# Routed feed-forward in eight groups of 256 slots and one of 128, with every group reading copied weights

**Profile.** How to read it: one execution, slowest core, us unless ns; L and a number is a source line. 1 busy time by engine, 2 the same in 40 slices (tenths; PEclk the granted TensorE clock), 3 DMA queues, 4 the chain that set the end, 5 groups by cost and what they waited for, 6 DMA issues and landing times.

```text
span 1077.5 us, 19333 instructions; the slowest of 8 cores (1071.6 to 1077.5 us)
## 1 busy us (share of the span) xinstructions
PE 1036.2 (96%) x6883; PEld 601.9 (56%) x6883; DVE 437.2 (41%) x832; ACT 363.6 (34%) x686; POOL 276.6 (26%) x296
## 2 busy tenths in 40 slices
PE   3889999999999999999999999999999999999994
PEld 1444454555554444444444444688888888844442
DVE  2755766688742221122111111355554544533331
ACT  3755666688741111111011100022222222244251
POOL 1114335664310000010243332010001000067653
PEclk9899999999999999999999999999999999999997
DMA  9671112343019832210343464155465534078532
GB/s 224 208 187 23 20 21 11 14 57 62 1 50 166 137 58 40 40 20 1 108 134 117 141 151 133 59 108 89 90 119 102 89 68 79 4 179 191 185 108 89
DMA packets 34060, 99.22 MB, mean 92 GB/s; under 512 B 8112, under 2 KB 8112, under 8 KB 31280
## 3 DMA queue, kind: packets, MB, share of 16 engines
q0 software_dynamic: 17216, 67.47, 32.1%
q1 hardware_dynamic: 16464, 29.93, 8.6%
q10 hardware_dynamic: 288, 0.58, 0.2%
HBM read 124.99 MB, written 22.05 MB: 136 GB/s over the span
## 4 chain that ended last, share of the span: by engine, by line
PE 92%; DMA 3%; DVE 2%; issue 1%; ACT 1%; DVEq 0%; POOL 0%; SPq 0%; ACTq 0%; POOLq 0%
PE pb L595 12%; PE pb L558 12%; PE pb L568 12%; PE pb L489 10%; PE pb L525 10%; PE pb L338 10%; PE pb L500 9%; PE pb L522 5%; DMA hT<-x 3%; PE pb L344 3%; PE pb L393 2%; PE pb L312 1%; PE pb L414 1%; PE pb L350 1%; PE pb L426 1%
## 5 line engine op out<-in xcount | busy, mean ns | idle before, releaser
L558 PE MATMUL pb<-xr,e 128*128 128x256 bf16 x1008 | 133.6, 273 | 0.9 <-DVE e L868 0.9
L568 PE MATMUL pb<-xr,e 128*128 128x256 bf16 x1008 | 133.6, 273 | 0.0
L338 PE MATMUL pb<-xr,e 128*128 128x512 bf16 x512 | 130.2, 380 | 1.7 <-DVE e L667 1.7
L1016 ACT ACTIVATE hT<-pb 128x256 bf16<-128x256 f32 x126 | 48.4, 384 | 228.1 <-PE pb L558 228.1
L489 PE MATMUL pb<-xr,gur 128*128 128x512 bf16 x512 | 119.8, 379 | 0.5 <-DVE e L700 0.5
L525 PE MATMUL pb<-e,hT 128*128 128x512 bf16 x512 | 115.7, 379 | 0.0
L500 PE MATMUL pb<-xr,gur 128*128 128x512 bf16 x448 | 105.8, 379 | 0.0
L558 PEld LDWEIGHTS pb<-xr,e 128*128 128x128 bf16 x1008 | 98.5, 98 | 12.7 <-issue 1.1
L568 PEld LDWEIGHTS pb<-xr,e 128*128 128x128 bf16 x1008 | 98.6, 98 | 11.4
L1072 POOL TENSOR_TENSOR misc<-misc 128x512 bf16<-128x512 bf16 x64 | 74.2, 1159 | 117.2 <-ACT misc L986 117.1
L835 DVE TENSOR_TENSOR hT<-hT,pb 128x512 bf16<-128x512 bf16 x56 | 38.5, 687 | 151.3 <-PE pb L500 151.3
(11 more groups left out here) (153 smaller groups left out, 1282.6 us busy)
## 6 DMA issues: line engine op xcount, KB each, us to landing
e<-GUr POOLq DMA_DIRECT2D x16, 1024.0 KB, 10.1
gur<-GUs POOLq DMA_DIRECT2D x16, 512.0 KB, 7.0
misc<-x SPq DMA_DIRECT2D x32, 256.0 KB, 3.1
z<-misc SPq DMA_DIRECT2D x32, 256.0 KB, 2.0
hT<-x SPq DMA_DIRECT2D x12, 512.0 KB, 7.1
e<-Wqk POOLq DMA_DIRECT2D x8, 512.0 KB, 7.4
e<-Ds POOLq DMA_DIRECT2D x2, 2048.0 KB, 21.4
e<-Dr POOLq DMA_DIRECT2D x8, 512.0 KB, 10.5
```

The costliest lines, as they stand in the source:

```text
L338: mm = pe.matmul(bank[:], wqk[it % 2][:, 0 if kind == "q" else 1, i, :], xnT[:, i, 512 * n:512 * (n + 1)], start=(i == 0), stop=(i == 7))
L558: mm = pe.matmul(pb[GB[n % 4]][:, 0:GSLOTS], wts[:, 0, td, :], xs(td, GSLOTS * g, GSLOTS * (g + 1)), start=(td == 0), stop=(td == 7))
L568: mm = pe.matmul(pb[UB[n % 4]][:, 0:GSLOTS], wts[:, 1, td, :], xs(td, GSLOTS * g, GSLOTS * (g + 1)), start=(td == 0), stop=(td == 7))
```

**Old kernel.**

- time before, median of 3 (lowest to highest): 1118.94 us (1085.85 to 1236.37)
- the profiled execution's own time: 1079.09 us
- its span, slowest of 8 cores (all cores): 1077.5 us (1071.6 to 1077.5)
- granted TensorE clock, mean of each core: 0.990 to 0.994
- TensorE matmul busy: 1036.2 us, 96%
- VectorE, ScalarE, GpSimd busy: 437.2, 363.6, 276.6 us
- TensorE waits from 600 us to the end: 0.9 us, once
- last matmul ends, last store issued: 1064.1 us, 1066.8 us

**Computes.**

```python
xn = layernorm(x)                                   # x: [2048, 1024] on each core
x + attention(xn) + ffn(xn)                         # attention: window of 128 and one global token, 16 heads

def ffn(flat):                                      # 2 experts, expert width 2048
    logits = flat @ W_router
    hard = one_hot(argmax(logits + router_bias), 2)
    w = where(hard > 0.5, hard + scores - stop_gradient(scores), 0)
    g = silu(einsum('nd,edf->enf', flat, Wg))
    u = einsum('nd,edf->enf', flat, Wu)
    y = einsum('enf,efd->end', g * u, Wd)
    return einsum('ne,end->nd', w, y) + silu(flat @ Sg) * (flat @ Su) @ Sd
```

**Patch.** There are 2176 slots instead of 2304: eight groups of 256 and a ninth of 128, taken in their natural order. A few small VectorE operations more compute the slot numbers: `l0` is the limit of the slots with expert 0's weights, expert 1's tokens count downward from 2047 and those that would fall under the limit, like those of expert 0 beyond it, are moved by an offset. Every group now reads copied weights: VectorE copies for the first eight groups, three groups ahead, with the first three copies made while the shared expert's output stage ends; ScalarE copies for the ninth. In the output stage 34 tiles of 128 slots are left instead of 36, each weight copy is issued ahead of the sum of the same tile, the copy of the first group has a buffer of its own and is made during the up stage, and ScalarE makes both halves of the ninth group's copy. There are six z buffers instead of three and four y buffers instead of three. The second output half's weights are loaded as four pieces ahead of the first store and four behind the second.

```diff
+NS = T + 128
 NTS = NS // 128
-GORDER = [0, NG - 1] + list(range(1, NG - 1))
+NJ = 2 * NTS
+NZ, NY = 6, 4
+LAST_N = 16 * NG - 1
 GB = (5, 0, 1, 2)
 UB = (6, 3, 4, 7)
...
-    hr = [part(hTr, 2 * NS * f, [NS]) for f in range(14)] + [part(a0, 2 * NS * i, [NS]) for i in range(2)]
+    hr = [part(hTr, 2 * NS * f, [NS]) for f in range(15)] + [part(a0, 0, [NS])]
...
-    dsel = [part(xr, 16384 * i, [8192]) for i in range(2)]
-    zrow = [part(misc, 2048 * i, [512], F32) for i in range(3)]
-    yout = [part(misc, 6144 + 2048 * i, [512], F32) for i in range(3)]
+    dsel = [[part(gur, 4608, [4096]), part(a0, 4608, [4096])]] + [
+        [part(xr, 16384 * i, [4096]), part(xr, 16384 * i + 8192, [4096])] for i in range(2)]
+    zrow = [part(misc, 2048 * i, [512], F32) for i in range(NZ)]
+    yout = [part(e0, 2048 * i, [512], F32) for i in range(NY)]
...
     def rn(n):
-        f, i = divmod(n, NG)
-        return f, GORDER[i], f * (NG - 2) + i - 2
+        f, g = divmod(n, NG)
+        return f, slice(GSLOTS * g, min(GSLOTS * (g + 1), NS))
 
     def rj(j):
-        dh, i = divmod(j // 2, NG)
-        return dh, GORDER[i], 2 * GORDER[i] + j % 2, dh * (NG - 2) + i - 2
+        dh, t = divmod(j, NTS)
+        return dh, t, dh * NG + t // 2
+
+    def last_tile(d):
+        dh, g = divmod(d, NG)
+        return NTS * dh + min(2 * g + 1, NTS - 1)
+
+    def down_copy(d):
+        return dsel[0] if d == 0 else dsel[1 + d % 2]
+
+    def down_copy_before(d):
+        return None if d < 3 else last_tile(d - 2)
...
         def routed_up(n):
-            f, g, d = rn(n)
-            if g == 0:
-                pe.wait_ge(raw_in[f % 2].sem, 16 * (f // 2 + 1))
-            if 0 < g < NG - 1:
-                pe.wait_ge(sel_vec.sem, sel_vec.at(d))
-                wts = sel[d % 4]
+            f, cols = rn(n)
+            width = cols.stop - cols.start
+            if n % NG == NG - 1:
+                pe.wait_ge(sel_act.sem, sel_act.at(n))
             else:
-                wts = raw[f % 2][:, 2048 * (g // (NG - 1)):2048 * (g // (NG - 1)) + 2048]
-            wts = wts.rearrange("p (a t c) -> p a t c", a=2, t=8)
+                pe.wait_ge(sel_vec.sem, sel_vec.at(n))
+            wts = sel[n % 4].rearrange("p (a t c) -> p a t c", a=2, t=8)
...
             for td in range(8):
-                mm = pe.matmul(pb[GB[n % 4]][:, 0:GSLOTS], wts[:, 0, td, :], xs(td, GSLOTS * g, GSLOTS * (g + 1)),
+                mm = pe.matmul(pb[GB[n % 4]][:, 0:width], wts[:, 0, td, :], xs(td, cols.start, cols.stop),
                                start=(td == 0), stop=(td == 7))
             mm.then_inc(rg_mm.sem, rg_mm.tick(n))
...
-            if dh == 0 and j % 2 == 0:
-                pe.wait_ge(ru_vec.sem, ru_vec.at(15 * NG + j // 2))
-            if g == 0 and j % 2 == 0:
-                pe.wait_ge(draw_in[dh].sem, 128)
-            if 0 < g < NG - 1 and j % 2 == 0:
+            if t % 2 == 0:
+                if dh == 0:
+                    pe.wait_ge(ru_vec.sem, ru_vec.at(15 * NG + t // 2))
                 pe.wait_ge(dsel_act.sem, dsel_act.at(d))
-                pe.wait_ge(dsel_vec.sem, dsel_vec.at(d))
+                if t < NTS - 1:
+                    pe.wait_ge(dsel_vec.sem, dsel_vec.at(d))
             bank = pb[DB[j % 4]]
             for f in range(16):
-                if 0 < g < NG - 1:
-                    w = dsel[d % 2][:, 512 * f:512 * (f + 1)]
-                else:
-                    lo = 4096 * (f % 8 // 4) + 2048 * (g // (NG - 1)) + 512 * (f % 4)
-                    w = draw[dh][f // 8][:, lo:lo + 512]
+                w = down_copy(d)[f // 8][:, 512 * (f % 8):512 * (f % 8) + 512]
                 mm = pe.matmul(bank[:], hr[f][:, 128 * t:128 * (t + 1)], w, start=(f == 0), stop=(f == 15))
...
-            v.tensor_copy(sloti, slotf[:, 1, :]).then_inc(slot_vec.sem, slot_vec.tick("i"))
-            v.tensor_scalar(out=gsel[:], in0=cst[:, 16:25], scalar1=den0[:, 0:1], scalar2=2048.0,
-                            op0=ALU.is_ge, op1=ALU.mult).then_inc(slot_vec.sem, slot_vec.tick("gsel"))
+            n0, l0 = den0[:, 0:1], cut[:, 9:10]
+            v.tensor_scalar(out=cut[:, 0:8], in0=cst[:, 16:24], scalar1=n0, scalar2=256.0,
+                            op0=ALU.is_le, op1=ALU.mult).then_inc(slot_vec.sem, slot_vec.tick("cuts"))
+            v.wait_ge(slot_vec.sem, slot_vec.at("cuts"))
+            v.reduce_sum(l0, cut[:, 0:8], axis=mybir.AxisListType.X).then_inc(slot_vec.sem, slot_vec.tick("l0"))
+            v.wait_ge(slot_vec.sem, slot_vec.at("l0"))
+            for e in range(NE):
...
+            v.tensor_scalar(out=gsel[:, 0:8], in0=cst[:, 77:85], scalar1=l0, scalar2=2048.0,
+                            op0=ALU.is_ge, op1=ALU.mult)
+            v.tensor_scalar(out=gsel[:, 8:9], in0=l0, scalar1=n0, scalar2=2048.0,
+                            op0=ALU.is_gt, op1=ALU.mult).then_inc(slot_vec.sem, slot_vec.tick("gsel"))
+            v.wait_ge(slot_vec.sem, slot_vec.at("room"))
+            for e in range(NE):
+                side = v.tensor_scalar(out=fix[:, e, :], in0=slotf[:, 1, :], scalar1=l0, scalar2=cut[:, 10 + e:11 + e],
+                                       op0=ALU.is_lt if e else ALU.is_ge, op1=ALU.mult)
...
+            v.tensor_mul(fix[:, 0, :], fix[:, 0, :], h0b)
+            v.tensor_mul(fix[:, 1, :], fix[:, 1, :], rtr[:, 3, :]).then_inc(slot_vec.sem, slot_vec.tick("mine"))
+            v.wait_ge(slot_vec.sem, slot_vec.at("mine"))
+            v.tensor_add(fix[:, 0, :], fix[:, 0, :], fix[:, 1, :]).then_inc(slot_vec.sem, slot_vec.tick("move"))
+            v.wait_ge(slot_vec.sem, slot_vec.at("move"))
+            v.tensor_add(sloti, slotf[:, 1, :], fix[:, 0, :]).then_inc(slot_vec.sem, slot_vec.tick("i"))
...
-        for m in range(32):
+        for m in range(21):
             z_evac(m)
-
         v.wait_ge(slot_vec.sem, slot_vec.at("gsel"))
-        pick = {g: v.value_load(gsel[0:1, g:g + 1]).with_bounds(min_val=0, max_val=2048) for g in range(1, NG - 1)}
-
...
+            elif n == 2:
                 v.wait_ge(d_mm.sem, d_mm.at(31))
-            if d >= 4:
-                n = NG * ((d - 4) // (NG - 2)) + 2 + (d - 4) % (NG - 2)
-                v.wait_ge(ru_mm.sem, ru_mm.at(n))
-            v.tensor_copy(sel[d % 4], raw[f % 2][:, bass.ds(pick[i + 1], 2048)]).then_inc(sel_vec.sem, sel_vec.tick(d))
+            if n >= 4:
+                v.wait_ge(ru_mm.sem, ru_mm.at(n - 4))
+            v.tensor_copy(sel[n % 4], raw[f % 2][:, bass.ds(pick[g], 2048)]).then_inc(sel_vec.sem, sel_vec.tick(n))
...
-            v.tensor_mul(hk, hk, pb[UB[n % 4]][:, 0:GSLOTS]).then_inc(ru_vec.sem, ru_vec.tick(n))
...
+            v.tensor_mul(hk, hk, pb[UB[n % 4]][:, 0:cols.stop - cols.start]).then_inc(ru_vec.sem, ru_vec.tick(n))
...
+            v.wait_ge(rd_mm.sem, rd_mm.at(j))
+            v.wait_ge(zrow_in[j % NZ].sem, 16 * (j // NZ + 1))
...
+        def down_select(d):
+            dh, g = divmod(d, NG)
+            if d == 1:
+                v.wait_ge(ru_mm.sem, ru_mm.at(LAST_N))
+            if g == 0:
+                v.wait_ge(draw_in[dh].sem, 128)
+            if d >= 3:
+                v.wait_ge(rd_mm.sem, rd_mm.at(down_copy_before(d)))
+            v.tensor_copy(by_quarter(down_copy(d)[1]),
+                          by_quarter(draw[dh][1])[:, :, bass.ds(pick[g], 2048)]).then_inc(
+                dsel_vec.sem, dsel_vec.tick(d))
+
+        for m in range(21, 32):
+            z_evac(m)
+            if m >= 29:
+                select(m - 29)
         for n in range(16 * NG):
-            f, g, d = rn(n)
-            while ahead < 16 * (NG - 2) and ahead <= f * (NG - 2) + max(d - f * (NG - 2), 0) + 2:
-                select(ahead)
-                ahead += 1
+            if n + 3 <= LAST_N and (n + 3) % NG < NG - 1:
+                select(n + 3)
+            if n == LAST_N - 8:
+                down_select(0)
             routed_mul(n)
-
...
         down_select(1)
-        for j in range(4 * NG):
+        down_select(2)
+        for j in range(NJ):
+            dh, t, d = rj(j)
+            if j == last_tile(d) and 1 <= d and d + 2 < 2 * NG and (d + 2) % NG < NG - 1:
+                down_select(d + 2)
             y_evac(j)
...
+        s.wait_ge(slot_vec.sem, slot_vec.at("gsel"))
+
+        pick = [s.value_load(gsel[0:1, g:g + 1]).with_bounds(min_val=0, max_val=2048) for g in range(NG)]
+
+        def select(n):
+            f = n // NG
+            s.wait_ge(raw_in[f % 2].sem, 16 * (f // 2 + 1))
+            s.wait_ge(ru_mm.sem, ru_mm.at(n - 4))
+            s.copy(sel[n % 4], raw[f % 2][:, bass.ds(pick[NG - 1], 2048)]).then_inc(sel_act.sem, sel_act.tick(n))
...
+        def down_select(d):
+            dh, g = divmod(d, NG)
+            if d == 1:
+                s.wait_ge(ru_mm.sem, ru_mm.at(LAST_N))
+            if g == 0:
+                s.wait_ge(draw_in[dh].sem, 128)
+            if d >= 3:
+                s.wait_ge(rd_mm.sem, rd_mm.at(down_copy_before(d)))
+            if g == NG - 1:
```

(165 more changed lines are left out.)

**Estimate beforehand.** TensorE was taken to bound the kernel from the routed stage on. Savings of 21.8 us, less 1.5 us for signals and up to 1 us for routing, net about 19.5 us off 1079 us; stated 1063 us, range 1052 to 1095.

**Effect.** The kernel now needs 0.85% less time.

| | before | after |
|---|---|---|
| time, median of 5 (lowest to highest) | 1085.85 us (1078.91 to 1236.37) | 1071.3 us (1067.51 to 1227.37) |
| ratio, 95% interval | | 0.9915 (0.9887 to 0.9944) |
| span of the profiled execution, slowest core | 1077.5 us | 1069.5 us |
| fastest to slowest core in it | 1071.6 to 1077.5 us | 1053.1 to 1069.5 us |

What follows compares the result with a forecast made beforehand.

Steps and rivals of the forecast that it cites:

- Narrower ninth group and early copies: Up stage: 256 matmuls at 128 instead of 256 columns save 13.6 us; early copies remove TensorE's 0.9 us wait.
- Two output tiles fewer, and ScalarE's double copies: Output stage: two tiles fewer save 6.9 us; ScalarE's copies and signals add 0.4 to 0.7 us at three places, 1.5 us.
- One tile of transposes fewer: Transposes on TensorE: one tile falls away, saving 0.45 us.
- Longer routing chain: Routing: the longer chain of small VectorE steps may cost attention up to 1 us.
- All of TensorE's saving lies on the path: Routed stage to the end: TensorE bounds the kernel, so what is taken from it, 21.8 us together, shortens the path.
- a case of all or nothing: Output stage: stores and z fetches queue behind eight weight pieces; if tiles stall past their buffers, some 25 us lost, near 1085 us.
- The sum and the stated time: Whole kernel: net saving about 19.5 us, 1.8% of the profiled 1079 us; stated time 1063 us.

**Why the prediction was half right: the work saved came true, the new order of the transfers took about half of it back.**

The main cause of the outcome: the change is worth some 21 us, and the order in which it issues its transfers takes 12 us of that back on the slowest core. It issues the weights of the second output half in two bursts of four pieces, with stores and z fetches queued behind them, and six z fetches in a row at the start of the up stage. With only these weight pieces and z fetches spread out and all else of the change kept, the kernel took 1058.2 us, ratio 0.9802, against 0.9915 for the change as it is.

- **Narrower ninth group and early copies.** Forecast: 13.6 us from 256 matmuls at 56 ns instead of 109, and 0.9 us of a wait. Measured: the up stage, counted to its last up product, went from 252.7 to 238.0 us on five of the eight cores, 14.7 us. Right. The price came from the transposes of the profile before, which have the same 128 columns.
- **Two output tiles fewer, and ScalarE's double copies.** Forecast: 6.9 us less, and 0.4 to 0.7 us more at each of three places. Measured on cores 0 and 2: 124.8 to 119.5 us and 124.3 to 119.1 us, so 5.2 to 5.3 us less; TensorE waits for ScalarE's copy twice, 0.5 us each. Right, with two places instead of three.
- **One tile of transposes fewer.** Forecast 0.45 us; the matmuls of the shared expert's output stage, among which they stand, went from 172.2 to 171.8 us. Right.
- **Longer routing chain.** Forecast up to 1 us in the attention. Not seen: the stretch with the query and key projections takes 237.7 to 241.3 us by core before and 238.7 to 241.3 us after, and the up stage begins at 681.1 to 687.0 us before and at 680.8 to 686.4 us after.
- **All of TensorE's saving lies on the path.** This is the step that failed. The prediction saw that stores and z fetches would queue behind the eight pieces, but named it only as a case of all or nothing, 25 us and a time near 1085 us, and gave it nothing in the sum. In the one profiled execution of the change it happens on every core, in part. A store behind four pieces lands after 19 to 22 us (on the four cores whose landings are recorded) instead of 3 to 8 us, and VectorE stands 9 to 14 us for its y buffer on every core. TensorE's four result banks and the copies made ahead absorb most of that: there TensorE itself stands still for at most 0.5 us on cores 0 and 2 and for 1.8 to 4.8 us on the others; cores 5 and 7 lose as much again and more later in the stage. In all, the output stage is 2 us over the 34 tiles' 117.3 us on the best core, about half of it ScalarE's double copies, and 13 to 15 us on the worst two. Evidence: the pieces spread brought all cores to 118.9 to 120.2 us; eight y buffers with the pieces as they were brought seven cores to 118.8 to 119.7 us although the stores landed later still; and the kernel before, with the bursts alone, lost 1.2%.
- **The sum and the stated time.** 1079 us less the net of 19.5 us is 1059.5 us, and the prediction states 1063 us; no term of it stands for the 3.5 us between. With the transfers spread the kernel took 1058.2 us, so it is the sum that came true there.
- **One number for eight cores.** The sum was made for one core. The output stage lies 2 to 15 us over its 34 tiles by core, and the time is that of the slowest. A buffer with room on an average core was read as room on all.

The Trainium skill, in "DMA: Bandwidth & Descriptors" under "Two DMAs through the same engine are not ordered", says that within one queue of one engine descriptors start in order. The landing times here agree with it: 12 us (median) for the stores in the burst on core 0, 5.4 us when the pieces were spread, at the same bytes over the stage.

Cores 0 to 3 show the effect in every run, and more steadily than the time. Over the runs behind the ratios, the slowest of these four took 1059.5 to 1063.0 us with the change as it is, 1055.2 to 1057.5 us with the pieces spread, 1056.1 to 1057.0 us with eight y buffers and the bursts kept, 1059.2 to 1062.2 us with the z fetches alone spread, and 1055.2 to 1056.6 us with both spread. So on them the bursts cost some 4 us, and more y buffers help as much as the other order.

On some cores a part of the loss is more than a wait for a late copy. On core 5 TensorE showed gaps of up to 1.25 us within groups of matmuls, with no wait before them, while six z fetches ran behind a weight load. The timeline:

```profile
716.03 0.27 PE L572 MATMUL pb<-xr,e 128*128 128x256 bf16 x1 [1.15 <-issue]
...
717.77 0.27 PE L582 MATMUL pb<-xr,e 128*128 128x256 bf16 x1 [1.25 <-issue]
718.62 0.50 PE L582 MATMUL pb<-xr,e 128*128 128x256 bf16 x3 [0.59 <-issue]
```

With the fetches spread the gaps were absent on all cores, in the two executions profiled (up stage, to its last gate product, 237.6 us against up to 243.3 us). What in the row of fetches holds up TensorE stays open, as does why it strikes cores 4, 5 and 7. The 12 us are the difference of the two ratios, 1.1% of 1080 us; how they divide between weight pieces and z fetches is not settled by the times, as the intervals overlap (pieces spread alone: 0.9863, from 0.9804 to 0.9922).

Cores 4 to 7 have a further source of loss that is not the change's and that no run here explains. Of the 17 runs of the kernel before behind the later ratios, four had core 5 or 7 at 1081.7 to 1086.0 us, while no core passed 1078.4 us in the others. With both the pieces and the fetches spread, the profiled execution had core 5 at 1074.6 us: it began its up stage at 693.9 us, 7 us behind any other core, and then took 130.1 us for the output stage, its longest gaps coming 87 us and more into it. A part of core 5's 132.4 us in the one profile of the change may be of this kind.

**What to carry to other kernels.**

When a change moves loads, ask of each short transfer on the same issuing engine how much stands ahead of it, and whether its buffers last that long; bulk loads are to be put between the short transfers, one at a time, or the short ones given more buffers. On eight cores take the bounds of a wait from the core with the least room, since the slowest core is the time. A work saving can be priced well from rows of the same shape: here the sum, 1059.5 us, lay within 2 us of the 1058.2 us measured with the transfers spread.

**What the runs showed of the hardware that was not expected.**

- The same program with the same bytes had output stages from 119.1 to 132.4 us on the eight cores of one execution; the kernel before had 124.3 to 124.8 us.
- A wait costs more than its length. On core 7 TensorE waited 3.4 us, and then the granted clock was 0.52, close to the lower of its two levels, for 3.4 us. The windows of core 7 (the wait, what follows, and later), in the columns of the window of core 0 above:

```profile
957.60:961.40 3.80, 0.40 (x2) 0.03 (x1) 2.02 (x3) 3.18 (x1) 0.45 (x1) 1.00 0.82 330
961.40:964.80 3.40, 3.39 (x9) 1.30 (x10) 2.97 (x4) 0.43 (x1) 2.86 (x3) 0.52 0.37 119
966.40:975.00 8.60, 8.60 (x42) 3.89 (x41) 2.64 (x3) 3.61 (x1) 6.98 (x7) 1.00 0.56 182
```

- On core 5 in the burst a copy of VectorE and one of ScalarE that wait for the same tile both began at 947.9 us, though the tile's last matmul was over at 945.3 us. By the trace it was the signal, not the work, that came 2.6 us late; it does not tell why:

```profile
944.88 0.38 PE L604 MATMUL pb<-xr,a 128*128 128x512 bf16 x1
...
947.89 1.23 DVE L924 COPY xr<-a 128x4096 bf16 x1 [4.37 <-remote]
947.93 3.60 ACT L1065 COPY xr<-e 128x4096 bf16 x1 [5.75 <-remote]
```
